# Unchosen keys removed on TensorE by an accumulated bf16 penalty instead of by VectorE's select, in an eight-core attention and mixture-of-experts kernel

## The edit

ScalarE's `exp` no longer reads untouched scores. `choose` now writes its marked copy as bf16; the new VectorE stage `hide` turns it into a bf16 tile that is NEG where a key was not chosen and 0 where it was; the new TensorE stage `drop` multiplies that tile by an identity and accumulates it onto the scores in PSUM, in one matmul per bank of 512 columns. `exp` waits for that, and writes the operand of `turn` directly. `select` is gone. The order of the whole SCHEDULE is another one; the experts' ScalarE table load became an item of its own, placed ahead of `gate.0`.

```diff
-        repl = sb("repl", [P, 2, T])
-        prob = sb("prob", [P, 2, T])
+        repl = sb("repl", [P, 2, T], BF16)
+        hide = sb("hide", [P, 2, T], BF16)
...
                 elif what == "exp":
                     wdt = P * (n + 1)
-                    act.wait_ge(chosen, n + 1)
+                    act.wait_ge(hidden, n + 1)
                     act.wait_ge(negm_ready, n + 1)
                     if n >= 2:
-                        wait_sides(act, "select", n - 2)
...
-                    nc.scalar.activation(prob[:, n % 2, 0:wdt], two("scores", n, wdt), ACT.Exp, bias=negm[:, n:n + 1],
+                        act.wait_ge(turned, n - 1)
+                    nc.scalar.activation(psel[:, n % 2, 0:wdt], two("scores", n, wdt), ACT.Exp, bias=negm[:, n:n + 1],
                                          scale=float(D) ** -0.5).then_inc(exped, 1)
...
+                elif what == "table":
+                    act.preload_act_table_set("gelu_and_others")
                 elif what == "act":
...
-                    if n == 0:
-                        act.preload_act_table_set("gelu_and_others")
...
-                elif what == "select" and SIDE[what][n] == "v":
+                elif what == "hide":
                     wdt = P * (n + 1)
-                    dve.wait_ge(exped, n + 1)
                     dve.wait_ge(chosen, n + 1)
                     if n >= 2:
-                        dve.wait_ge(turned, n - 1)
-                    v.scalar_tensor_tensor(out=psel[:, n % 2, 0:wdt], in0=repl[:, n % 2, 0:wdt], scalar=MARK, in1=prob[:, n % 2, 0:wdt],
-                                           op0=ALU.is_equal, op1=ALU.mult).then_inc(side_signal("select", n), 1)
+                        dve.wait_ge(hidden, n - 1)
+                    v.tensor_scalar(hide[:, n % 2, 0:wdt], repl[:, n % 2, 0:wdt], MARK / 2, NEG, ALU.is_gt, ALU.mult).then_inc(hide_ready, 1)
...
+                elif what == "drop":
+                    pe.wait_ge(hide_ready, n + 1)
+                    pe.wait_ge(chosen, n + 1)
+                    for k0 in range(0, P * (n + 1), CH):
+                        wdt = min(CH, P * (n + 1) - k0)
+                        last = mm(ps[:, BANK["scores", n] + k0 // CH, 0:wdt], identb[:], hide[:, n % 2, k0:k0 + wdt], start=False, stop=True, skip_group_check=True)
+                    last.then_inc(hidden, 1)
                 elif what == "turn":
-                    wait_sides(pe, "select", n)
+                    pe.wait_ge(exped, n + 1)
...
 # SCHEDULE, a stretch of the first attention
-bias.0 choose.2 turn.0@7 turn.1@6 takeT.0 top.3 q.2@5 exp.2 takeT.1 choose.3 av.0@0 takeq.2 negm.3 av.1@6 rden.0 select.2 exp.3 scores.4@4 rden.1 x1.0
+takeX.2 turn.1@1 q.2@2 hide.2 takeT.1 drop.2 av.1@1 negm.2 bias.1 top.3 takeq.2 rden.0 choose.3 hide.3 rden.1 drop.3 x1.0 scores.4@2 stats.0 exp.2 negm.3
```

More of the change, by code:

```diff
@@ L141 @@
         "moreh": "avav",
-        "select": "vvvvvvvv",
         "pads": "vvvp",
@@ L169 @@
 SCHEDULE = """
-pads.0 idle.0@3 pads.1 pads.2 values.0 pads.3 ln.0 ln.1 fold.0@2 agg.0 ln.2 idle.1@1 root.0 ln.3 takefold.0 idle.2@4 agg.1 root.1 xn.0 xn.1 xT.0@2
-fold.1@3 xn.2 takeX.0 xn.3 ln.4 q.0@2 ln.5 ln.6 xT.1@5 ln.7 takeq.0 agg.2 takefold.1 root.2 scores.0@2 takeX.1 scores.1@6 top.0 choose.0 q.1@1 top.1
-negm.0 vo.0@3 takeq.1 choose.1 negm.1 exp.0 xn.4 exp.1 scores.2@0 xn.5 xn.6 takevo.0 xn.7 xT.2@4 select.0 top.2 scores.3@2 takeX.2 select.1 negm.2
-bias.0 choose.2 turn.0@7 turn.1@6 takeT.0 top.3 q.2@5 exp.2 takeT.1 choose.3 av.0@0 takeq.2 negm.3 av.1@6 rden.0 select.2 exp.3 scores.4@4 rden.1 x1.0
@@ L174 @@
[L174 to L197, removed]
@@ L198 @@
-out.4 down.6@1 out.5 down.7@7 out.6 out.7
+ln.0 lower.0 idle.0@4 ln.1 agg.0 ln.2 idle.1@2 ln.3 fold.0@1 pads.0 root.0 agg.1 root.1 xn.0 idle.2@6 xn.1 xT.0@5 nqk.0 xn.2 ln.4 xn.3 takefold.0 takeX.0 ln.5
+q.0@1 ln.6 fold.1@6 ln.7 takeq.0 pads.1 xT.1@7 agg.2 scores.0@1 root.2 scores.1@2 top.0 choose.0 top.1 takeX.1 q.1@5 takefold.1 hide.0 vo.0@4 choose.1 drop.0
+xn.4 xn.5 takeq.1 hide.1 negm.0 negm.1 scores.2@6 xn.6 xn.7 exp.0 drop.1 takevo.0 turn.0@7 bias.0 top.2 exp.1 xT.2@1 takeT.0 pads.2 scores.3@5 av.0@7 choose.2
@@ new lines @@
+takeX.2 turn.1@1 q.2@2 hide.2 takeT.1 drop.2 av.1@1 negm.2 bias.1 top.3 takeq.2 rden.0 choose.3 hide.3 rden.1 drop.3 x1.0 scores.4@2 stats.0 exp.2 negm.3
+turn.2@0 x1.1 stats.1 exp.3 z.0 takeT.2 turn.3@6 top.4 pads.3 takeT.3 choose.4 zroot.0 negm.4 scores.5@4 zc.0 av.2@0 hide.4 drop.4 top.5 rden.2 x1.2 zT.0@7
+av.3@6 choose.5 rden.3 hide.5 negm.5 scores.6@0 takez.0 kq.0@7 x1.3 stats.2 exp.4 takekq.0 values.0 drop.5 stats.3 scores.7@2 exp.5 z.1 turn.4@5 top.6 vo.1@7
+choose.6 hide.6 rms.0 takeT.4 zroot.1 drop.6 takevo.1 turn.5@5 top.7 av.4@7 negm.6 rms.1 seed.0 choose.7 takeT.5 rms.2 zc.1 zT.1@5 negm.7 hide.7 rms.3 drop.7
@@ new lines @@
+rden.4 x1.4 rms.4 exp.6 kn.0 av.5@1 takez.1 kq.1@0 exp.7 stats.4 hi.0 turn.6@6 turn.7@3 v.0@2 rden.5 x1.5 takekq.1 stats.5 z.2 takeT.6 zroot.2 r1.0 av.6@1
+rms.5 rms.6 zc.2 zT.2@7 seed.1 takeV.0 takeT.7 rms.7 rms.8 rms.9 mid.0 rden.6 moreh.0 takez.2 x1.6 av.7@5 kq.2@3 kn.1 lo.0 more.0 qT.0@7 hi.1 keyT.0@4 r1.1
+rden.7 moreh.1 mid.1 x1.7 takekq.2 idle.3@2 takeK.0 more.1 lo.1 keyT.1@3 stats.6 stats.7 v.1@2 rms.10 rms.11 z.3 takeQ.0 keyT.2@1 zroot.3 seed.2 rms.12
+takeK.1 takeV.1 takeK.2 rms.13 keyT.3@6 rms.14 takeK.3 y.0 zc.3 m.0@4 qT.1@2 takeQ.1 kn.2 hi.2 v.2@6 mr.0 r1.2 zT.3@1 m.1@2 takez.3 m.2@4 most.0 mid.2 v.3@1
@@ new lines @@
+mr.1 kq.3@7 moreh.2 mr.2 lo.2 more.2 y.1 takeV.2 takekq.3 rms.15 qT2.0@6 rms.16 m.3@2 takeQ2.0 most.1 takeV.3 keyT.4@7 mr.3 keyT.5@1 takeK.4 seed.3 qT2.1@4
+rms.17 qT.2@0 rms.18 m.4@6 takeQ2.1 rms.19 s2.0@2 takeQ.2 takeK.5 kn.3 e2.0 s2.1@4 mr.4 e2.1 m.5@0 s2.2@6 hi.3 e2.2 mr.5 m.6@2 v2.0@4 r1.3 most.2 root.3 v2.1
+most.3 mid.3 s2.3@0 mr.6 v2.2 lo.3 e2.3 more.3 m.7@5 moreh.3 m.8@2 mr.7 v2.3 keyT.6@7 keyT.7@0 qT.3@1 takeK.6 m.9@5 qT2.2@7 takeK.7 qT2.3@0 mr.8 takeQ.3
+m.10@2 takeQ2.2 takeQ2.3 sums.0 mr.9 s2.4@0 e2.4 m.11@6 mr.10 s2.5@4 s2.6@2 e2.5 m.12@0 mr.11 s2.7@4 e2.6 mr.12 most.4 e2.7 m.13@6 m.14@4 m.15@0 qT2.4@3 mr.13
@@ new lines @@
+v2.4@2 v2.5 most.5 v2.6 mr.14 v2.7 takeQ2.4 qT2.5@6 m.16@3 mr.15 takeQ2.5 s2.8@5 mr.16 e2.8 m.17@0 sums.1 back.0@7 s2.9@3 back.1@2 mr.17 m.18@5 e2.9 m.19@0
+s2.10@3 inverse.0 inverse.1 heads.0 v2.8@7 mr.18 most.6 v2.9 e2.10 s2.11@5 mr.19 e2.11 heads.1 m.20@3 qT2.6@0 m.21@1 mr.20 s2.12@5 v2.10 v2.11 takeQ2.6
+s2.13@3 e2.12 e2.13 mr.21 s2.14@5 most.7 v2.12 qT2.7@0 s2.15@1 e2.14 s2.16@3 y.2 v2.13 e2.15 s2.17@1 takeQ2.7 s2.18@5 v2.14 e2.16 e2.17 v2.15 v2.16@0 s2.19@1
+s2.20@3 v2.17 e2.18 e2.19 v2.18 sums.2 e2.20 aoT.0@7 s2.21@5 s2.22@1 e2.21 e2.22 takeA.0 s2.23@3 v2.19 e2.23 v2.20 proj.0@5 s2.24@6 s2.25@1 v2.21 x2.0 v2.22
@@ new lines @@
+v2.23 e2.24 s2.26@6 s2.27@4 e2.25 x2.1 e2.26 v2.24 root.4 v2.25 e2.27 s2.28@1 e2.28 x2.2 s2.29@6 xfT.0@3 e2.29 takeF.0 back.2@5 v2.26 v2.27 v2.28 v2.29
+table.0 gate.0@3 base.0 hb.0@6 inverse.2 hb.1@7 sums.3 logits.0 logits.1 back.3@0 act.0 logits.2 heads.2 hb.2@2 inverse.3 heads.3 act.1 hb.3@1 hb.4@7 act.2
+aoT.1@5 logits.3 logits.4 hb.5@0 act.3 silu.0 takeA.1 gtanh.0 win.0 hb.6@1 win.1 act.4 act.5 proj.1@5 hb.7@7 act.6 x2.3 win.2 x2.4 act.7 silu.1 weights.0
+root.5 weights.1 hb.8@0 act.8 x2.5 hb.9@5 hb.10@2 act.9 hb.11@4 weights.2 act.10 act.11 hb.12@7 hb.13@0 act.12 weights.3 xfT.1@3 weights.4 glu.0 takeF.1
@@ new lines @@
+act.13 hb.14@4 down.0@1 hb.15@7 glu.1 win.3 act.14 hb.16@0 gate.1@6 act.15 base.1 win.4 weights.5 hb.17@2 logits.5 act.16 weights.6 hb.18@4 logits.6 logits.7
+act.17 logits.8 logits.9 weights.7 act.18 win.5 gtanh.1 weights.8 hb.19@3 weights.9 hb.20@5 act.19 hb.21@6 silu.2 win.6 out.0 down.1@2 act.20 act.21
+weights.10 hb.22@3 hb.23@4 act.22 win.7 silu.3 weights.11 hb.24@1 win.8 act.23 act.24 hb.25@3 weights.12 out.1 weights.13 hb.26@7 win.9 hb.27@6 weights.14
+act.25 act.26 weights.15 down.2@4 act.27 down.3@2 weights.16 hb.28@1 out.2 act.28 out.3 hb.29@5 glu.2 glu.3 weights.17 down.4@4 out.4 act.29 down.5@7 out.5
@@ L199 @@
+down.6@1 down.7@3 out.6 out.7
 """
@@ L386, in build @@
         chosen = sem("chosen")
+        hide_ready = sem("hide_ready")
+        hidden = sem("hidden")
         exped = sem("exped")
@@ L676, in _ @@
                     continue
[L677 to L684, removed]
+                if what == "pads":
                     clear_pads(pool, n)
@@ L733, in _ @@
                     wdt = P * (n + 1)
-                    act.wait_ge(chosen, n + 1)
+                    act.wait_ge(hidden, n + 1)
                     act.wait_ge(negm_ready, n + 1)
                     if n >= 2:
-                        wait_sides(act, "select", n - 2)
-                    if SIDE["select"][n] == "p":
-                        nc.scalar.activation(repl[:, n % 2, 0:wdt], repl[:, n % 2, 0:wdt], ACT.Exp, bias=negm[:, n:n + 1], scale=float(D) ** -0.5)
-                    nc.scalar.activation(prob[:, n % 2, 0:wdt], two("scores", n, wdt), ACT.Exp, bias=negm[:, n:n + 1],
```

(12 more changed lines are left out.)

## What the kernel has to compute

```python
# first attention; x is (2, 1024, 128), summaries = layernorm(x), K = 8
q = summaries @ Wq + bq;  k = summaries @ Wk + bk;  v = summaries @ Wv + bv
scores = einsum('bnd,bmd->bnm', q, k) / sqrt(128) + causal       # -inf above the diagonal
topk_vals, topk_idx = top_k(scores, 8)
sparse = full_like(scores, -inf).at[..., topk_idx].set(topk_vals)
x = x + softmax(sparse) @ v @ Wo + bo
# second block; h = rms(layernorm(x)), then
# causal attention of 16 heads of 8 features (rms-normed q and k), projection,
# rms norm, gate, top 2 of 4 experts (gelu / silu MLPs), residual
```

## Where the time went without the edit

| | before |
|---|---|
| time, median of 3 runs (us) | 98.89 (98.62 to 98.94) |
| profiled execution: span of the slowest core (us) | 97.1 (all cores 96.2 to 97.1) |
| granted TensorE clock, every core | 1.000 |
| TensorE matmul, busy | 92.2 us, 95% |
| VectorE, busy | 80.8 us, 83% |
| ScalarE, busy | 64.4 us, 66% |
| GpSimd, busy | 30.5 us, 31% |
| chain that ended last | TensorE 43%, VectorE 27%, GpSimd 11%, issue 7%, ScalarE 5%, DMA 4% |

### Its profile

One profiled execution on the slowest core, in us unless ns is written; L12 is line 12 of the kernel. 1 busy time (PEld: TensorE's weight loads), 2 busy tenths in 40 slices (PEclk: granted clock), 3 DMA queues, 4 the chain that ended last, 5 costly groups with the idle time before them and its releaser, 6 DMA issues.

```text
span 97.1 us, 3270 instructions; the slowest of 8 cores (96.2 to 97.1 us)
## 1 busy us (share of the span) xinstructions
PE 92.2 (95%) x1266; PEld 72.0 (74%) x1266; DVE 80.8 (83%) x268; ACT 64.4 (66%) x154; POOL 30.5 (31%) x83
## 2 busy tenths in 40 slices
PE   5998999999999979999999999999999999999990
PEld 6895857669599959886885865554547779999990
DVE  6268999999999997979999999999983246896981
ACT  1515665256488997998699369257888899766640
POOL 6572463085050295482632710101013020020000
PEclk9999999999999999999999999999999999999999
DMA  2959997000000000000000000000000000000000
GB/s 39 213 123 309 279 296 280 15 0 0 5 8 0 17 7 3 7 17 0 0 0 7 0 0 7 0 0 7 0 7 0 7 0 10 0 0 7 3 27 27
DMA packets 2384, 4.19 MB, mean 43 GB/s; under 512 B 320, under 2 KB 1856, under 8 KB 2368
## 3 DMA queue, kind: packets, MB, share of 16 engines
q1 hardware_dynamic: 1936, 3.64, 13.1%
q10 hardware_dynamic: 432, 0.34, 1.5%
HBM read 3.72 MB, written 0.13 MB: 40 GB/s over the span
## 4 chain that ended last, share of the span: by engine, by line
PE 43%; DVE 27%; POOL 11%; issue 7%; ACT 5%; DMA 4%; DVEq 0%; POOLq 0%; ACTq 0%
PE ps L1319 9%; PE ps L1286 8%; DVE mx L927 7%; PE ps L1255 6%; PE ps L1271 5%; DVE m L847 4%; DMA xs<-in_x 4%; PE ps L1329 4%; DVE psel L861 3%; DVE repl L853 3%; POOL sm L604 3%; PE ps L1095 2%; PE ps L1232 2%; PE ps L1257 2%; DVE tmp L498 2%
## 5 line engine op out<-in xcount | busy, mean ns | idle before, releaser
L927 DVE TENSOR_REDUCE mx<-ps 128x1 f32<-128x768 f32 (+3 forms) x22 | 23.7, 1119 | 0.4 <-PE ps L1257 0.3
L799 ACT ACTIVATE pt<-ps 128x512 f32<-128x512 f32 (+3 forms) x30 | 19.1, 686 | 3.6 <-PE ps L1276 1.9
L1255 PE MATMUL ps<-kst,qst 64*64 64x512 bf16 (+1 forms) x96 | 13.5, 349 | 0.0
L1286 PE MATMUL ps<-pt,vg 128*32 128x128 f32 (+3 forms) x240 | 10.3, 299 | 0.0
L1186 PE MATMUL ps<-xT,qT 128*128 128x512 f32 (+3 forms) x24 | 9.2, 497 | 0.4 <-ACT qT L728 0.3
L1201 PE MATMUL ps<-vo,pselT 128*128 128x129 f32 x72 | 9.0, 277 | 0.0
L1201 PEld LDWEIGHTS ps<-vo,pselT 128*128 128x128 f32 x72 | 8.5, 191 | 0.8 <-ACT prob L741 0.6
L1271 PEld LDWEIGHTS ps<-qst,kst 64*128 64x128 bf16 x240 | 5.4, 94 | 4.6 <-issue 1.4
L741 ACT ACTIVATE prob<-ps,negm 128x128 f32<-128x128 f32 (+7 forms) x8 | 5.8, 742 | 4.2 <-DVE repl L853 3.8
L1271 PE MATMUL ps<-qst,kst 64*128 64x64 bf16 (+3 forms) x240 | 8.4, 196 | 0.2
L1257 PE MATMUL ps<-cst,identb 64*64 64x256 bf16 x64 | 8.4, 269 | 0.0
(11 more groups left out here) (174 smaller groups left out, 212.4 us busy)
## 6 DMA issues: line engine op xcount, KB each, us to landing
w<-in_wts SPq DMA_DIRECT2D x1, 1024.0 KB, 11.1
w<-in_wts SPq DMA_DIRECT2D x1, 962.0 KB, 8.3
xq<-in_xp SPq DMA_DIRECT2D x1, 640.0 KB, 5.1
xs<-in_x SPq DMA_DIRECT2D x2, 128.0 KB, 3.8
xs<-in_x SPq DMA_DIRECT2D x1, 256.0 KB, 5.5
cst<-in_place SPq DMA_DIRECT2D x1, 160.0 KB, 8.4
w<-in_wqkvo ACTq DMA_DIRECT2D x1, 132.0 KB, 3.7
w<-in_wqkvo ACTq DMA_DIRECT2D x1, 128.0 KB, 4.2
```

Of the source, the lines that this page charges most:

```text
L799: nc.scalar.activation(pt[:, n % NPT, :, :, 0:wdt], two("s2", n, 2 * CH).rearrange("p (a n q) -> p a n q", a=2, n=4)[:, :, :, 0:wdt], ACT. ...
L927: v.tensor_reduce(mx[:, g, p:p + np_], two("m", n, np_ * keys).rearrange("p (n k) -> p n k", n=np_), AX_X, ALU.max, negate=True).then_inc( ...
L1255: last = mm(both[rr, at:at + wdt], stack(g)[rr, p + i, :], kst[rr, p + i, k0:k0 + wdt], start=True, stop=not diag)
L1286: last = mm(bank[32 * i:32 * i + 32, :, at:at + half], vg[:, kb, 4 * quad + i, :], pt[:, n % NPT, :, i, 0:half], start=first, stop=final)
```

## A guess before measuring

The prediction took VectorE to set the pace where the change acts, with TensorE leading in the late part. It summed 98.9 - 3.3 (VectorE's saving) + 0.8 (longer tile path) to 96.4 us, range 95.0 to 98.7 us.

## On the chip

New time over old: 1.0364, so slower.

| | before | after |
|---|---|---|
| time, median (us) | 98.89 (98.62 to 98.94) | 102.51 (101.67 to 103.09) |
| ratio, 95% interval | | 1.0364 [1.0303, 1.0425] |
| profiled execution: span of the slowest core (us) | 97.1 | 101.2 (all cores 99.4 to 101.2) |
| VectorE, busy (us) | 80.8 | 80.3 |
| TensorE matmul, busy (us) | 92.2 | 93.8 |

The account below looks back on a forecast made before the run.

Parts of the forecast that it names:

- What VectorE saves: First attention: eight selects of 5.9 us become eight bf16 marking passes, estimated 2.2 us, at most 3.3; saving 2.6 to 3.7 us.
- The sum: Whole kernel: 98.9 us, less 3.3 us for VectorE, plus 0.8 us for the longer tile path, giving 96.4 us.
- That this saving counts: First attention: VectorE sets the pace, so work taken off it early lets everything behind start earlier; 3.3 us taken off.
- their price: TensorE, 4608 added columns of bf16 accumulation: about 2.0 us, at a place where it waits for VectorE.
- The longer path of a tile: Each tile's exponential now waits for the new pass and the new matmul; charged 0.8 us with several tiles in flight.
- The new order: The other order of the work elsewhere in the kernel: charged nothing.
- The named way to the other side: New pass no faster than select; 2.0 us of accumulation and longer tile paths delay turns about 1 us: 99.9 us; slower 0.12.

## Looking back

### Why the prediction was wrong

**What VectorE saves: right.** The forecast was that eight selects of 5.9 us become eight bf16 marking passes of about 2.2 us, at most 3.3 us, and so a saving of 2.6 to 3.7 us. They took 2.9 us, a saving of 3.0 us. (The sum took off 3.3 us, a figure inside that range for which no working is given.) From 128 to 1024 columns a marking pass grew from 176 to 419 ns, 0.27 ns a column, and a select from 281 to 1218 ns, 1.05 ns a column, 3.9 times as much. The Trainium skill, page "VectorE: DVE Perf Modes", section "The perf-mode tier table (the rule you actually need)", gives a bf16 `tensor_scalar` within SBUF four elements where the plain rate has one; the trace agrees.

**That this saving counts: wrong, and this is the step that failed.** The prediction read VectorE's 6.97 of 7 us and 7.97 of 8 us as the pace, and put down TensorE's 6.86 of 7 us and 7.99 of 8 us as overlap, with gaps in which it waits for VectorE. In the order of before TensorE had no gap to give. With the marking passes, no penalty matmuls and the exponential waiting for the replace pass alone, in the order of before, the kernel took 1.0021 [0.9977, 1.0066] times the kernel before. From 22.8 to 26.2 us TensorE's groups of matmuls started at the same distances from each other, to 0.01 us, as in the kernel before, although VectorE had less to do; and from 12 to 35 us TensorE had no idle of 0.2 us or more in either. So they waited for nobody. The Trainium skill, page "Perfetto Trace Analysis", section "Identifying the Most-Contended Engine", warns that the busy share of matmuls is a poor measure of how near TensorE is to its peak; here the start-to-start distances, not the share, decided it, and they said that it was full.

**The main cause of the loss.** TensorE was full in the kernel before. The change gives matmul columns to an engine that had no time left, and takes time from one whose relief is worth nothing by itself. Most of the loss is there without the new order: the new way in the order of before took 101.96 us. There, step by step, as ratios to the kernel before: marking passes alone 1.0021; with the 4608 penalty columns, put ahead of the transposes, where nothing but TensorE's own queue waits for them, 1.0211 [1.0194, 1.0228]; with the columns ahead of the exponential, which waits for them, 1.0263 [1.0196, 1.0331]. The columns are thus the largest step, 1.9% or 1.9 us (1.2 us by the medians, 99.62 to 100.85 us, which are from different chips), and the same columns added to the unchanged kernel cost 1.45% [0.43%, 2.47%]. The prediction had their price about right, 2.0 us, and left it out of the sum.

**The longer path of a tile.** It was charged 0.8 us. In the order of before the wait cost 1.1 us by the medians, 101.96 against 100.85 us, and 0.5% by the ratios, whose intervals overlap. ScalarE stood idle for 7.7 us in sum until penalty matmuls ended, where the kernel before had 3.8 us behind VectorE's replace passes; in TensorE's queue these matmuls take their turn behind whole score groups of up to 1.7 us. The prediction named the longer path and not this queue.

**The new order.** It was charged nothing. The changed kernel is at 1.0364 [1.0303, 1.0425] and the new way in the order of before at 1.0263 [1.0196, 1.0331], with intervals that overlap. By the medians the new order adds 0.5 us, and that is in the executions in which a core had a lowered TensorE clock (below): the two of the changed kernel without one took 101.67 and 102.00 us, no more than the new way in the order of before, 101.86 to 102.05 us. But in the new order the first attention has another limit, VectorE. From its first maximum pass to the end of tile 7's replace pass it took 21.1 to 21.3 us on the eight cores, without an idle of 0.2 us or more, in place of 19.0 to 19.1 us. With the penalty matmuls cut to 32 columns this stretch stayed at 21.0 to 21.3 us (102.84 us in all), and with the exponential freed of its wait at 20.9 to 21.0 us (102.15 us), so TensorE's added work and the wait for it make at most 0.2 us of it. With the select kept in the new order the stretch took 23.4 to 24.5 us and the kernel 106.26 us: there the change gains 3.7 us on the select, but that only gives back a part of what the order costs.

What fills VectorE again can be read from its passes on core 5: 1.2 us less in marking passes than in selects, but 1.3 us more in the normalising passes beside GpSimd, about 0.5 us of clears that the kernel before had done while it waited for its inputs, and about 1.4 us of the next stages' work, 0.9 us of it sums, taken in ahead of the last tile. Putting single ones right did not help: with the clears put early the kernel took 102.37 us and with the bias additions put later 102.45 us, as other VectorE passes were then held up beside GpSimd. No kernel with all of them taken away was run, and how the 2 us divide stays open.

**The named way to the other side: wrong mechanism.** It said 99.9 us if the marking pass were no faster than the select. The marking pass was fast, and the time still went up, by 3.6 us.

### What to carry to other kernels

Two engines can be full at once, and work moved from one to the other is then a loss of what it costs the second. Before work is put on TensorE, compare the starts of its matmul groups with the groups' own lengths at full pace: where each starts when the one before has had its time, there is no gap, whatever the chain and the other engine's busy share say. A stage put between two others through an in-order queue can cost its place in that queue and not only its own length: here twelve matmuls of 0.2 to 0.4 us each kept ScalarE waiting 7.7 us in sum. And a new order can move the limit from one full engine to the other; then test each engine for gaps again.

### What the runs showed of the hardware

VectorE passes within SBUF were held up to the end of a GpSimd addition or clear beside them. Beside GpSimd additions of 1.27 us, a marking pass of 384 columns took 0.76, 1.04 and 1.28 us in three kernels, and 0.26 us where none ran; a pair of normalising passes took 1.55 and 1.82 us in place of 0.60 us. Each ended 0.1 to 0.4 us after GpSimd did. The select, with two tensor inputs, was held too: with the select kept in the new order, the one of 256 columns took 1.03 us beside such an addition, in place of 0.41 us. Timeline of core 5 of that kernel:

```profile
14.17 1.27 POOL L673 TENSOR_TENSOR xq<-xq,bvo 128x512 f32<-128x512 f32 x1
...
14.69 1.03 DVE L860 SCALAR_TENSOR_TENSOR psel<-repl,prob 128x256 f32<-128x256 f32 x1
```

The maximum and replace passes, which read PSUM, kept their times: one of 768 columns took 0.95 us beside an addition and without. GpSimd was held as well: in the kernel before, one of its scales, 0.19 us alone, took 0.54 us beside a select and ended 0.04 us after it. The Trainium skill, page "Perfetto Trace Analysis", section "Optimizing Scalar/DVE Operations", says that the two engines share an SBUF read port, which a two-port VectorE operation holds as an exclusive lock; that one engine waited out the other here agrees with a shared port. So the exposure to GpSimd is not new with the marking pass. What is new is where such passes fall: in the kernel before none was held beside the two additions of 1.27 us. The prediction charged nothing for it.

TensorE's clock fell on some of the changed kernel's cores. Windows view, core 0 of the changed kernel (TensorE busy is the first figure after the length, the granted clock follows GpSimd's):

```profile
5.00:8.00 3.00, 1.39 (x9) 1.00 (x10) 2.35 (x15) 0.70 (x3) 1.60 (x4) 0.90 0.48 110
8.00:10.00 2.00, 2.00 (x10) 1.84 (x9) 1.28 (x12) 0.47 (x1) 0.55 (x2) 0.50 0.97 250
10.00:12.00 2.00, 2.00 (x12) 1.68 (x12) 1.34 (x7) 0.91 (x4) 1.01 (x3) 0.79 1.00 267
```

From 5 to 8 us it had worked 1.39 of 3 us, and from 8 to 10 us it was granted 0.50, the level of 1.2 GHz. Core 5 of the same execution had worked 1.84 of 3 us and kept 1.00, and core 5 of the kernel before 2.98 of 3 us. The new order puts more of its idle matmuls ahead of 4.8 us and fewer into this stretch. Of 24 executions of kernels in the new order 12 had a core at a mean clock of 0.979 to 0.984; of 28 executions of the kernel before, taken beside the experiments, none had, and of 22 of the other kernels in its order two, both without the penalty matmuls. That the place of the idle matmuls is the cause was not tested. Two of the four timed executions of the changed kernel had cores at a mean clock of 0.983 and took 103.02 and 103.09 us; the two without took 101.67 and 102.00 us. So this makes about 1.2 us in the executions that have it, part of what the median of the new order shows, and the others still lose 2.8 to 3.1 us.
